# The per-token maximum of the FFN's hidden layer, taken group by group

**Profile.** How to read it: one execution, slowest core, us unless ns; L and a number is a source line. 1 busy time by engine, 2 the same in 40 slices (tenths; PEclk the granted TensorE clock), 3 DMA queues, 4 the chain that set the end, 5 groups by cost and what they waited for, 6 DMA issues and landing times.

```text
span 8813.1 us, 53012 instructions; the slowest of 8 cores (8763.6 to 8813.1 us)
## 1 busy us (share of the span) xinstructions
PE 3866.9 (44%) x15500; PEld 1589.3 (18%) x15718; DVE 3723.1 (42%) x6328; ACT 1208.6 (14%) x1870; POOL 797.3 (9%) x747
## 2 busy tenths in 40 slices
PE   0044454443545434555555553333354463354453
PEld 0011111111111111222222221111121121121121
DVE  4436545453554643222222223444344434344434
ACT  0020211202112020111111111111210210210210
POOL 0002101020210202000000000000022012022012
PEclk9976676766777766777766776566676666676676
DMA  3322131232222215000000002111232133232133
GB/s 128 139 63 76 62 77 57 67 85 77 86 67 67 63 52 140 9 5 5 5 5 5 5 1 62 48 48 38 76 100 80 52 93 97 75 100 81 48 96 100
DMA packets 576695, 560.45 MB, mean 64 GB/s; under 512 B 368898, under 2 KB 508482, under 8 KB 555810
## 3 DMA queue, kind: packets, MB, share of 16 engines
q1 hardware_dynamic: 521138, 454.28, 17.1%
q0 software_dynamic: 55280, 102.77, 4.6%
HBM read 475.23 MB, written 92.27 MB: 64 GB/s over the span
## 4 chain that ended last, share of the span: by engine, by line
DVE 36%; PE 35%; DMA 11%; ACT 8%; issue 7%; another core or an unknown queue 1%; POOL 1%; DVEq 1%; ACTq 0%; POOLq 0%; SPq 0%
DVE Rh L587 5%; DVE bca L666 5%; PE psA L1015 3%; PE psD L397 3%; DVE ar L517 3%; DVE g L540 3%; PE psA L759 3%; PE psB L1015 3%; ACT g L560 3%; PE psB L759 3%; PE psE L759 2%; PE psG L759 2%; PE psF L759 2%; PE psA L864 2%; DMA wba<-wq2s 2%
## 5 line engine op out<-in xcount | busy, mean ns | idle before, releaser
L574 POOL TENSOR_TENSOR g<-g,hbc 128x512 f32<-128x512 f32 (+2 forms) x640 | 711.8, 1142 | 3285.9 <-DVE hbc L345 3265.5
L587 DVE TENSOR_SCALAR Rh<-g 128x512 bf16<-128x512 f32 (+2 forms) x640 | 653.2, 1081 | 115.4 <-POOL g L574 103.1
L666 DVE TENSOR_REDUCE bca<-g 128x512 f32<-128x16384 f32 (+2 forms) x20 | 440.8, 22040 | 47.8 <-ACT g L560 40.4
L560 ACT ACTIVATE g<-g 128x512 f32<-128x512 f32 (+1 forms) x512 | 279.8, 616 | 848.8 <-DVE hedge L553 848.6
L354 PE MATMUL psF<-identf,bca 128*128 128x128 f32 (+1 forms) x132 | 36.3, 425 | 795.7 <-DVE bca L666 665.3
L1015 PE MATMUL psA<-y,wqh 128*128 128x512 bf16 x992 | 277.2, 426 | 223.0 <-ACT cosf L966 81.8
L759 PE MATMUL psA<-rp,wba 128*128 128x512 bf16 x356 | 143.8, 569 | 361.7 <-DMA wba<-wq1s 191.1
L1015 PE MATMUL psB<-y,wqh 128*128 128x512 bf16 x1008 | 256.7, 400 | 96.1 <-ACT silq L1027 31.8
L1048 DVE COPY vtm<-psT 128x512 bf16<-128x512 bf16 x64 | 27.2, 424 | 637.7 <-PE psT L1043 600.9
L759 PE MATMUL psA<-rp,wbb 128*128 128x512 bf16 x510 | 158.0, 465 | 165.2 <-ACT g L560 165.0
L327 PE MATMUL psC<-rows,onesr 1*128 1x512 f32 (+2 forms) x120 | 94.1, 875 | 257.5 <-DVE rows L1292 127.0
(11 more groups left out here) (320 smaller groups left out, 7678.6 us busy)
## 6 DMA issues: line engine op xcount, KB each, us to landing
wba<-wq1s SPq DMA_DIRECT2D x64, 1024.0 KB
wbb<-wq1s SPq DMA_DIRECT2D x64, 1024.0 KB
wba<-wq2g SPq DMA_DIRECT2D x64, 1024.0 KB
wbb<-wq2g SPq DMA_DIRECT2D x64, 1024.0 KB
wba<-wq2s SPq DMA_DIRECT2D x48, 1024.0 KB
wbb<-wq2s SPq DMA_DIRECT2D x32, 1024.0 KB
xs<-ar POOLq DMA_DIRECT2D x14, 2048.0 KB, 14.0
wfull<-w1T SPq DMA_DIRECT2D x1, 16384.0 KB
```

The lines of the kernel that those rows point to most:

```text
L560: vsil = k.rec("sc", lambda e, c=c, ncol=ncol: e.activation(g[:, c * 512:c * 512 + ncol], g[:, c * 512:c * 512 + ncol], AF.Silu), wait=[(" ...
L574: vpool = k.rec("gp", lambda e, hc=hc, w=w: e.tensor_tensor(g[:, hc * 512:hc * 512 + w], g[:, hc * 512:hc * 512 + w], hbc[:, 0:w], ALU.mul ...
L587: vR = k.rec("ve", lambda e, hc=hc, w=w: e.tensor_scalar(Rh[:, hc * 512:hc * 512 + w], g[:, hc * 512:hc * 512 + w], MAGIC, -MAGIC, ALU.add ...
L666: vv = k.rec("ve", lambda e: e.reduce_max(bca[:, 512:512 + w], gvv, AX.X, apply_absolute_value=True), wait=[("sc", vs)], inc="ve", drain=True)
```

**Timings so far.**

| what | value |
|---|---|
| time, median of 2 runs | 8796.36 us (8788.38 to 8804.33) |
| profiled execution: its own time | 8814.6 us |
| profiled execution: span of its slowest core | 8813.1 us |
| spans of the 8 cores | 8763.6 to 8813.1 us |
| busy: PE / DVE / ACT / POOL | 44% / 42% / 14% / 9% |
| chain that ended last: DVE / PE / DMA / ACT | 36% / 35% / 11% / 8% |
| line L666, the maximum over the chunks | 440.8 us busy, x20; 5% of the chain |
| mean granted TensorE clock, cores 0 to 3 and 4 to 7 | 0.709 and 0.701 of full speed |

**Computes.**

```python
def act_quant(x):
    scale = 127.0 / jnp.clip(jnp.max(jnp.abs(x), axis=-1, keepdims=True), 1e-05)
    return jnp.clip(jnp.round(x * scale), -128, 127) / scale

def bit_linear(x, w):
    xq = x + jax.lax.stop_gradient(act_quant(x) - x)
    wq = w + jax.lax.stop_gradient(weight_quant(w) - w)
    return jnp.einsum('bsd,hd->bsh', xq, wq)

h = bit_linear(x, w1)                       # 1024 -> 4096
h = depthwise_conv1d(h.transpose(0, 2, 1), conv_w, conv_b)   # 3 taps over tokens
h = h.transpose(0, 2, 1)
h = jax.nn.silu(h)
return bit_linear(h, w2)                    # 4096 -> 1024

x = x + 0.5 * ffn(layernorm(x))
x = x + attn(layernorm(x))
x = x + 0.5 * ffn(layernorm(x))
```

**Modification.**

`hidden_rows` may now be given the maximum over the chunks. In a full window each group of four chunks is reduced when its Silu is done, and from the second group on the result is merged into a running maximum in the columns 512 to 1023 of `bca`, by way of columns 1024 to 1535. The windows of one token keep the reduction over all chunks.

```diff
-    def hidden_rows(w):
+    def hidden_rows(w, pmax=None):
         vs = k.bar("sc", inc="sc")
-        gvv = g[:].rearrange("p (c t) -> p t c", c=HCH)[:, 0:w, :]
-        vv = k.rec("ve", lambda e: e.reduce_max(
-            bca[:, 512:512 + w], gvv, AX.X, apply_absolute_value=True),
-            wait=[("sc", vs)], inc="ve", drain=True)
+        if pmax is None:
+            gvv = g[:].rearrange("p (c t) -> p t c", c=HCH)[:, 0:w, :]
+            vv = k.rec("ve", lambda e: e.reduce_max(
+                bca[:, 512:512 + w], gvv, AX.X, apply_absolute_value=True),
+                wait=[("sc", vs)], inc="ve", drain=True)
+        else:
+            vv = pmax
         vv = cross_max(bca[:, 512:], w, rows[0:1, 1024:1024 + w],
                        [("ve", vv)])
...
                     wb_free[id(wb)] = k.v("te")
+                    gslc = g[:, cg * 2048:(cg + 1) * 2048].rearrange(
+                        "p (c t) -> p t c", c=4)[:, 0:w, :]
+                    if cg == 0:
+                        pmax = k.rec("ve", lambda e, gslc=gslc, w=w:
+                                     e.reduce_max(
+                            bca[:, 512:512 + w], gslc, AX.X,
+                            apply_absolute_value=True),
+                            wait=[("sc", k.v("sc"))], inc="ve", drain=True)
+                    else:
+                        k.rec("ve", lambda e, gslc=gslc, w=w: e.reduce_max(
+                            bca[:, 1024:1024 + w], gslc, AX.X,
+                            apply_absolute_value=True),
+                            wait=[("sc", k.v("sc"))], drain=True)
+                        pmax = k.rec("ve", lambda e, w=w: e.tensor_tensor(
+                            bca[:, 512:512 + w], bca[:, 512:512 + w],
+                            bca[:, 1024:1024 + w], ALU.max),
+                            inc="ve", drain=True)
                 st8["w1te"] = k.v("te")
             else:
                 tail_col()
-            vbc = hidden_rows(w)
+                pmax = None
+            vbc = hidden_rows(w, pmax=pmax)
```

**Estimate beforehand.** A chain, not an engine, was taken to bound the W1 windows: 27.5 - 4.5 = 23.0 us saved a window, times 16 = 368 us off 8796 us. Predicted 8430 us, between 8395 and 8490 us.

**Effect.** Run time went down by 4.3%.

The kernel after took 8426.87 us (median of 11 runs), the kernel before 8798.51 us (median of 10). The ratio of the means is 0.9567, 95% interval 0.9539 to 0.9595: faster by 4.3%, which is 356 to 406 us; between the medians it is 372 us.

What follows compares the result with a forecast made beforehand.

Steps and rivals of the forecast that it cites:

- The old reduction lay on the path with its whole length: End of each full W1 window: VectorE's 27.5 us maximum over 32 chunks runs alone, and TensorE's transposes wait for it.
- Work on VectorE grows, from 27.5 to some 34 us a window: Sixteen full W1 windows: eight reductions of 3.6 us and seven maxima of 0.69 us replace one 27.5 us instruction.
- 4.5 us fit into the 8.1 us for which VectorE waits after a group: First seven groups of a window: about 4.5 us of new work each fits between Silu's end and the next convolution step.
- Only the eighth group's 4.5 us stay on the path: Window's end: 4.5 us stays of 27.5 us, saving 23.0 us a window, 368 us over sixteen.
- Little is given back behind the maximum: From transposes to rounding and W2 weight loads: lengths stay, little given back, as W2's two buffers fill during the last two groups.
- The way to the other side, all eight groups serial at about 8930 us: Full windows: gaps don't hold the new work, 8.5 us more a window, about 8930 us; no separate chance given.

**Why the prediction was right.**

The main cause: a 27.5 us reduction stood alone at the end of each of sixteen windows, and all but its last eighth now runs while VectorE waits for TensorE anyway. TensorE's wait for the hidden maximum fell by 371.2 us in all, 23.2 us a window, and the kernel by 372 us between the medians. With the same eight reductions and seven maxima placed together at the window's end, the kernel took 8915.27 us, some 105 us more than the kernel before: none of the gain comes from the shorter instructions. (This run and those below stood beside 8813.34 us for the kernel before, so the differences given go by the ratios to it.)

- **The old reduction lay on the path with its whole length.** Right. In the last full window the stretch from the reduction's start to the transposes that follow fell from 27.66 to 4.56 us, and TensorE's wait fell by the same 23.1 us.
- **Work on VectorE grows, from 27.5 to some 34 us a window.** Right: some 34 us, and VectorE's busy time rose from 3723.1 to 3826.7 us. A sum by busy time would have called the change a loss.
- **4.5 us fit into the 8.1 us for which VectorE waits after a group.** Right. A reduction took 3.65 us and the maximum 0.69 us, and in the last full window VectorE still waited 3.70 us after those of the sixth group. ScalarE's wait for the convolution was 848.6 us before and after. With the seven reductions run twice the kernel took 8452.92 us, some 20 us more than the change; with three in each it took 8847.73 us, about 415 us more. The room is thus close to two reductions and a maximum, as the 8.1 us of one wait had said.
- **Only the eighth group's 4.5 us stay on the path.** Right. With that reduction alone run twice the kernel took 8506.93 us, some 73 us more than the change, and TensorE waited 60.3 us longer, 3.77 us a window.
- **Little is given back behind the maximum.** Right: from the first full window of an FFN pass to the eighth, a window became 23.1 us shorter and its wait 23.2 us. The whole kernel's time fell by 356 to 406 us, which can't tell 368 us, as forecast, from 381 us, the middle of that interval.
- **The way to the other side, all eight groups serial at about 8930 us.** It did not happen. With the work made serial at the window's end the kernel took 8915.27 us: 7.7 us more on the path of a window, where 8.5 us were forecast, and about 105 us more in all, where some 135 us were.

That the forecast of 8430 us came within 3 us of the measured 8426.87 us was luck in part, as the runs of one kernel spread by more than that. What it rested on was not: each term was one row's duration, times the number of windows, and asked of each row what its neighbours on the other engines did meanwhile.

**What to carry to other kernels.**

A reduction over a tile that is filled piece by piece can be taken piece by piece: only the last piece needs to stand behind the last producer, even where the pieces cost more in sum (34 against 27.5 us here). Look first for the engine's wait between two pieces, name what ends it, and compare its length with a piece: here 8.1 us held one reduction and a maximum with room to spare, just about two, and not three. An engine's busy share says nothing on that; the idle time before the next instruction of its chain, and the wait of the engine that it feeds, do.

**What the runs showed of the hardware.**

An element of these reductions costs more than one of a reduction over contiguous data. From 128x2048 to 128x16384 elements the time rises from 3.62 us (at the window's end, with the other engines idle) to 27.51 us, which is 1.67 ns an element and 0.2 us fixed. The kernel before also sums up the magnitudes of a weight tile whose elements lie side by side; its group, from VectorE's groups of the kernel before with shapes apart:

```profile
L280 DVE TENSOR_REDUCE wsum<-wfull 128x1 f32<-128x32768 f32 x2 | 68.6, 34286 | 115.8 <-DMA wfull<-w2T 60.6 <-DMA wfull<-w1T 55.3
```

That is 34,286 / 32,768 = 1.05 ns an element. In the hidden maximum, elements that follow one another lie 2048 bytes apart; the two also differ in the operation (a sum and a maximum) and in the number of results, so the runs don't show that the distance alone does it. The Trainium skill says in "SBUF — State Buffer", section "Door 1: The DMA port swizzle", that an access which crosses to a new 16-byte line pays a penalty; the trace's 1.67 against 1.05 ns agrees with that, and no run here isolated it.

With all eight reductions at the window's end, where the other engines stood still, one took 3.62 us in the mean; in the change, where TensorE and ScalarE work beside seven of eight, 3.65 us: running it in the waits cost about 1%.
